# Edge chunks of a graph layer: destination sums in one fp32r pass, source one-hots on GpSimd, chunk groups spread over eighteen tiles

### What does this kernel compute?

```python
def gps_layer(x, src, dst, edge_weight, ...):      # x [1250, 1024], 40000 edges sorted by dst
    xn = layernorm(x)
    # graph part
    w_out, w_in = segment_sum(edge_w, src), segment_sum(edge_w, dst)
    deg_out, deg_in = clip(segment_sum(1, src), 1), clip(segment_sum(1, dst), 1)
    c   = edge_w * rsqrt(w_out[src] * w_in[dst])
    msg = (xn * rsqrt(deg_out)[:, None])[src] * c[:, None]
    agg = segment_sum(msg, dst) * rsqrt(deg_in)[:, None]
    gnn = relu(agg @ W + b)
    # linear attention over 16 heads, then 8 experts, top 2, with SwiGLU
    x = x + gnn + linear_attention(xn)
    return x + moe(layernorm(x))
```

### What does the change do?

The destination one-hot is written as fp32r, and its matmul has four columns (1, the weight rounded to fp32r, the rest of the weight, 1) and is one pass instead of the fp32 form. The two parts of the weight come from GpSimd, which also writes the source one-hots, one instruction a chunk. VectorE writes the four destination one-hots of a group in one instruction, ahead of the group's four adds, and then adds; its loop is a turn of two groups as before. ScalarE's and TensorE's code for the groups is unrolled. The 104 groups are spread evenly over the 144 steps of the last eighteen y tiles, one after every step or second step, and none comes after the last tile. A block has 130 columns instead of 129. The y read-back has three buffers instead of four, at another place; the offsets are loaded later, and empty chunk slots hold -1 instead of 0.

```diff
-GT0 = 3
-GL = (NGR - 2) // (2 * NT - GT0) // 2
-BW = 129
+YB = 3
+GT0 = 2
+BW = 130
...
+        ohd = at(CST + 6656, [128, 2, CG, 128], FR, "ohd")
         ohs = at(CST + 10752, [128, 2, CG, 128], F32, "ohs")
-        assert NCH * 16 <= 6656 and CST + 14848 <= EBO - 4096
+        offs = at(CST + 14848, [1, NCH], I32, "offs")
+        wfr = at(A + 80000, [128, 2, CG, 4], FR, "wfr")
+        assert NCH * 16 <= 6656 and CST + 14848 + NCH * 4 <= EBO - 4096
...
-        yraw = at(RAW, [TT, 4, D], F32, "yraw")
+        yraw = at(SL + 20480, [TT, YB, D], F32, "yraw")
...
-            sp.wait_ge(offs_st, 16)
-            sp.dma_start(offs[:, :], offs_d.rearrange("(o k) -> o k", o=1)).then_inc(offs_in, 16)
...
             load_group(7)
+            sp.wait_ge(offs_st, 16)
+            sp.wait_ge(place_ok, NBLK)
+            sp.dma_start(offs[:, :], offs_d.rearrange("(o k) -> o k", o=1)).then_inc(offs_in, 16)
...
+        steps_y = 8 * (2 * NT - GT0)
+
+        def groups_after(n, s):
+
+            at_ = 8 * (n - GT0) + s
+            return [k for k in range(NGR) if k * steps_y // NGR == at_]
...
-            def weighted(p, n):
-
+            def weighted(k):
+
+                p = k % 2
+                act.wait_ge(ohd_ok, k + 1)
+                act.copy(mvt[:, p, :, TT:TT + 2], rl[:, k * CG:(k + 1) * CG, 2:4]).then_inc(act_step, 1)
                 for c in range(CG):
-                    if c % 2 == 0:
-                        act.wait_ge(ohd_ok, n * 2 + (1 + c // 2))
-                        act.copy(mvt[:, p, c:c + 2, TT:TT + 2], rl[:, bass.ds(n * CG + c, 2), 2:4]).then_inc(act_step, 1)
-                    act.activation(mvt[:, p, c, 0:TT], ohd[:, p, c, 0:TT], ACT.Copy,
-                                   scale=rl[:, bass.ds(n * CG + c, 1), 2]).then_inc(mv_ok, 1)
+                    act.activation(mvt[:, p, c, 0:TT], ohd[:, p, c, 0:TT].bitcast(F32), ACT.Copy,
+                                   scale=rl[:, k * CG + c, 2:3]).then_inc(mv_ok, 1)
 
             act.wait_ge(phiq_ok, 24)
             for n in range(2 * NT):
-                if n >= GT0:
-                    with act.Fori(0, GL) as it:
-                        for p in range(2):
-                            weighted(p, it * 2 + (2 * GL * (n - GT0) + 2 + p))
+                for j in range(8 if n >= GT0 else 0):
+                    if n == NT - 1 and j < 7:
+                        split_hi(7, s0_hi, slots=(j,))
+                    for k in groups_after(n, j):
+                        weighted(k)
                 if n == NT - 1:
-                    split_hi(7, s0_hi)
+                    split_hi(7, s0_hi, slots=(7,))
                 act.wait_ge(proj, HG * UNITS + n + 1)
...
+            steps.then(nc.gpsimd.memset(wfr[:, :, :, :].bitcast(F32), 1.0))
+            pool.wait_ge(rl_in, 16)
+            for k in range(NGR):
+                if k >= 2:
+                    pool.wait_ge(ch_mm, k - 1)
+                w = rl[:, k * CG:(k + 1) * CG, 2:3]
+                steps.then(nc.gpsimd.tensor_copy(wfr[:, k % 2, :, 1:2], w))
+                nc.gpsimd.tensor_tensor(wfr[:, k % 2, :, 2:3], w, wfr[:, k % 2, :, 1:2].bitcast(F32), ALU.subtract).then_inc(wfr_ok, 1)
+                for c in range(CG):
+                    nc.gpsimd.tensor_scalar(ohs[:, k % 2, c, 0:TT], iota[:, :], rl[:, k * CG + c, 0:1], None, ALU.is_equal).then_inc(ohs_ok, 1)
...
-            def one_hots(p, n, k):
-
-                a, oh, done = ((1, ohd, ohd_ok), (0, ohs, ohs_ok))[k // 2]
-                h = k % 2
-                v.tensor_tensor(oh[:, p, 2 * h:2 * h + 2, 0:TT], iota[:, None, :].broadcast_to([128, 2, TT]),
-                                rl[:, bass.ds(n * CG + 2 * h, 2), a:a + 1].broadcast_to([128, 2, TT]), ALU.is_equal).then_inc(done, 1)
+            def one_hots(p, k):
+
+                v.tensor_tensor(ohd[:, p, :, 0:TT], iota[:, None, :].broadcast_to([128, CG, TT]),
+                                rl[:, bass.ds(k * CG, CG), 1:2].broadcast_to([128, CG, TT]), ALU.is_equal).then_inc(ohd_ok, 1)
 
             off_regs = [dve.alloc_register(f"off{k}") for k in range(2 * CG)]
 
-            def offsets(n):
-
-                dve.reg_load(off_regs, offs[0:1, bass.ds(n * CG, 2 * CG)])
+            def offsets(k):
+
+                dve.reg_load(off_regs, offs[0:1, bass.ds(k * CG, 2 * CG)])
                 return [nc.snap(r, min_val=0, max_val=(NB - 1) * BW) for r in off_regs]
 
-            def add_blocks(p, n, at_, more=True):
-
-                dve.wait_ge(ch_mm, n + 1)
+            def add_blocks(p, k, at_, more=True):
+
+                dve.wait_ge(ch_mm, k + 1)
+                if more:
+                    one_hots(p, k + 2)
                 for c in range(CG):
                     blk = adj[:, bass.ds(at_[CG * p + c], BW)]
-                    dve.wait_ge(adj_sum, n * CG + (2 * CG + c))
-                    v.tensor_tensor(blk, blk, P[0:TT, 4 + 2 * p + c // 2, (c % 2) * BW:(c % 2 + 1) * BW], ALU.add).then_inc(adj_sum, 1)
-                    if more:
-                        one_hots(p, n + 2, c)
+                    dve.wait_ge(adj_sum, k * CG + (2 * CG + c))
+                    v.tensor_tensor(blk, blk, P[0:TT, 4 + 2 * p + c // 2, (c % 2) * 256:(c % 2) * 256 + BW], ALU.add).then_inc(adj_sum, 1)
 
             for p in range(2):
-                for k in range(4):
-                    one_hots(p, p, k)
-            for k in range(2 * NT - GT0):
-                if k + GT0 == NT:
+                one_hots(p, p)
+            dve.wait_ge(offs_in, 16)
+            half = sum(len(groups_after(n, j)) for n in range(GT0, NT) for j in range(8)) // 2
+            for lo_, hi_ in ((0, half), (half, NGR // 2 - 1)):
+                if lo_:
                     split_lo(7, s0_hi, s0_lo)
-                with dve.Fori(0, GL) as it:
-                    at_ = offsets(it * 2 + 2 * GL * k)
+                with dve.Fori(lo_, hi_) as it:
+                    at_ = offsets(it * 2)
                     for p in range(2):
-                        add_blocks(p, it * 2 + (2 * GL * k + p), at_)
+                        add_blocks(p, it * 2 + p, at_)
             at_ = offsets(NGR - 2)
             for p in range(2):
                 add_blocks(p, NGR - 2 + p, at_, more=False)
...
-            steps.then(v.tensor_reduce(nrm[:, 3, :], a4[:, :, :, TT + 3], X, ALU.add))
+            v.tensor_reduce(nsc[:, 0, :], a4[:, :, :, TT + 3], X, ALU.add)
+            steps.then(v.tensor_reduce(nrm[:, 3, :], a4[:, :, :, TT + 4], X, ALU.add))
+            steps.then(v.tensor_tensor(nrm[:, 2, :], nrm[:, 2, :], nsc[:, 0, :], ALU.add))
...
-            def chunk_group(p, n):
-                pe.wait_ge(adj_sum, n * CG + CG)
+            def chunk_group(k):
+
+                p = k % 2
+                pe.wait_ge(adj_sum, k * CG + CG)
+                pe.wait_ge(wfr_ok, k + 1)
                 for c in range(CG):
-                    pe.wait_ge(ohs_ok, n * 2 + (1 + c // 2))
-                    pe.wait_ge(mv_ok, n * CG + (c + 1))
-                    b, a = 4 + 2 * p + c // 2, (c % 2) * BW
-                    mm(P[0:TT, b, a:a + TT + 2], ohs[:, p, c, 0:TT], mvt[:, p, c, 0:TT + 2], start=True, stop=True)
-                    ins = mm(P[0:TT, b, a + TT + 2:a + BW], ohd[:, p, c, 0:TT], mvt[:, p, c, TT:TT + 2], start=True, stop=True)
+                    pe.wait_ge(ohs_ok, k * CG + c + 1)
+                    pe.wait_ge(mv_ok, k * CG + (c + 1))
+                    b, a = 4 + 2 * p + c // 2, (c % 2) * 256
+                    mm(P[0:TT, b, a + TT + 1:a + TT + 5], ohd[:, p, c, 0:TT], wfr[:, p, c, :], start=True, stop=True)
+                    ins = mm(P[0:TT, b, a:a + TT + 2], ohs[:, p, c, 0:TT], mvt[:, p, c, 0:TT + 2], start=True, stop=True)
                 ins.then_inc(ch_mm, 1)
 
             for n in range(2 * NT):
                 g, i = n // NT, n % NT
                 if n >= 4:
                     pe.wait_ge(g_evac, n - 3)
+
                 def between(s, n=n):
 
-                    if n >= GT0 and 1 <= s <= 2 * GL:
-                        k = 2 * GL * (n - GT0) + s - 1
-                        chunk_group(k % 2, k)
-                ins = row_tile(P[0:TT, n % 4, :], i, 6 + g, i == 0, i == NT - 1, between)
+                    for k in groups_after(n, s):
+                        chunk_group(k)
+
+                ins = row_tile(P[0:TT, n % 4, :], i, 6 + g, i == 0, i == NT - 1, between if n >= GT0 else None)
                 ins.then_inc(proj, 1)
                 if i == NT - 1:
                     pe.wait_ge(proj, HG * UNITS + n + 1)
                     pe.nop().then_inc(w_used, 1)
-            for p in range(2):
-                chunk_group(p, NGR - 2 + p)
```

More of the change, by code:

```diff
@@ L168, in build @@
         lower = at(take(500), [TT, TT], F32, "lower")
-        offs = at(take(NCH * 4), [1, NCH], I32, "offs")
         stats = at(take(48), [TT, 2, 6], F32, "stats")
@@ L189, in build @@
         pk = at(take(8 * BC), [TT, 2, BC], F32, "pk")
-        o = max(o, CST + 17600)
         t_b = at(take(4096), [128, 2, SC], F32, "t_b")
```

(35 more changed lines are left out.)

### What does the profiler show before the change?

One profiled execution on the slowest core, in us unless ns is written; L12 is line 12 of the kernel. 1 busy time (PEld: TensorE's weight loads), 2 busy tenths in 40 slices (PEclk: granted clock), 3 DMA queues, 4 the chain that ended last, 5 costly groups with the idle time before them and its releaser, 6 DMA issues.

```text
span 1676.6 us, 25491 instructions
## 1 busy us (share of the span) xinstructions
PE 1455.0 (87%) x7996; PEld 1258.7 (75%) x7996; DVE 964.1 (58%) x2373; ACT 463.8 (28%) x1185; POOL 569.9 (34%) x474
## 2 busy tenths in 40 slices
PE   2489999879988899999987999760999999999996
PEld 2367888757878699899975777630988987987984
DVE  7956556556453578888886555394165355346341
ACT  2112011212021255655552000102143333334220
POOL 1788888888887000000001111025031231231210
PEclk9999999989999889999998999755999999999998
DMA  4222022222022300000017333307175584584541
GB/s 144 63 65 53 3 52 34 54 44 53 3 52 34 120 13 14 17 17 20 13 33 195 119 126 98 124 1 221 47 229 139 145 243 135 159 235 147 157 123 33
DMA packets 70969, 149.98 MB, mean 89 GB/s; under 512 B 20291, under 2 KB 30699, under 8 KB 70890
## 3 DMA queue, kind: packets, MB, share of 16 engines
q1 hardware_dynamic: 45281, 108.63, 20.8%
q0 software_dynamic: 23600, 38.82, 11.0%
q10 hardware_dynamic: 2009, 1.51, 0.3%
HBM read 116.24 MB, written 34.91 MB: 90 GB/s over the span
## 4 chain that ended last, share of the span: by engine, by line
PE 74%; DVE 13%; DMA 5%; issue 4%; ACT 1%; POOL 1%; DVEq 1%; ACTq 0%; SPq 0%; POOLq 0%; PEldq 0%
PE P L1193 20%; PE P L1194 19%; PE P L1195 19%; PE P L1326 7%; PE P L1327 3%; PE P L1413 1%; PE P L1372 1%; DMA yraw<-y_d 1%; DMA bq<-bqkv 1%; DVE s_lo L790 1%; PE P L1258 1%; DVE hits L1113 1%; PE P L1218 1%; PE P L1272 1%; DMA attn_d<-sa 1%
## 5 line engine op out<-in xcount | busy, mean ns | idle before, releaser
L663 POOL DMA_INDIRECT rec_d<-rec,place_e x320 | 404.5, 1264 | 136.8 <-issue 136.8
L1193 PE MATMUL P<-s_hi,xt_hi 128*125 128x512 f32 x480 | 206.3, 430 | 7.9 <-DVE s_lo L790 7.9
L1194 PE MATMUL P<-s_lo,xt_hi 128*125 128x512 f32 x480 | 194.1, 404 | 0.0
L1195 PE MATMUL P<-s_hi,xt_lo 128*125 128x512 f32 x480 | 193.5, 403 | 0.0
L674 POOL TENSOR_TENSOR xt<-xt,at 125x1024 f32<-125x1024 f32 x10 | 24.0, 2397 | 478.6 <-DMA at<-attn_d 478.6
L1326 PE MATMUL P<-mvt,ohs 128*125 128x127 f32 x832 | 180.2, 308 | 5.1 <-DVE ohs L944 4.7
L1193 PE MATMUL P<-ex_hi,s_hi 128*128 128x392 f32 x512 | 176.7, 345 | 5.3 <-PE P L1195 5.3
L1194 PE MATMUL P<-ex_lo,s_hi 128*128 128x392 f32 x512 | 175.2, 342 | 0.0
L1195 PE MATMUL P<-ex_hi,s_lo 128*128 128x392 f32 x512 | 174.6, 341 | 0.0
L725 POOL DMA_INDIRECT out<-arow,places_tok x32 | 41.3, 1289 | 336.2 <-DVE arow L1164 330.9
L960 DVE TENSOR_TENSOR adj<-adj,P 125x129 f32 x416 | 118.2, 284 | 58.1 <-PE P L1327 35.8
(11 more groups left out here) (226 smaller groups left out, 2881.3 us busy)
## 6 DMA issues: line engine op xcount, KB each, us to landing
raw<-wmain SPq DMA_DIRECT2D x32, 512.0 KB, 5.4
raw<-wpre SPq DMA_DIRECT2D x32, 512.0 KB, 5.3
raw<-wgate SPq DMA_DIRECT2D x32, 512.0 KB, 4.3
raw<-wpost SPq DMA_DIRECT2D x32, 512.0 KB, 4.6
rec_d<-rec,place_e POOLq DMA_INDIRECT x320, 2.6
attn_d<-sa SPq DMA_DIRECT2D x8, 625.0 KB
xin<-x SPq DMA_DIRECT2D x10, 448.0 KB
y_d<-t_b SPq DMA_DIRECT2D x20, 224.0 KB
```

Of the source, the lines that this page charges most:

```text
L663: pool.indirect_dma_start(out=rec_d, out_offset=bass.IndirectOffsetOnAxis(ap=place_e[:, k:k + 1], axis=0), in_=rec[:, k, :], in_offset=Non ...
L1193: mm(out, lh, rh, start=first, stop=False)
L1194: mm(out, lh, rl_, start=False, stop=False)
L1195: return mm(out, ll, rh, start=False, stop=last)
```

### How long did it take before?

| | |
|---|---|
| time, median of 3 (lowest to highest) | 1687.91 us (1677.53 to 1695.84) |
| the profiled execution, its time / its span | 1678.33 us / 1676.6 us |
| busy in the span | TensorE 1455.0 us (87%), VectorE 964.1 (58%), GpSimd 569.9 (34%), ScalarE 463.8 (28%) |
| first chunk matmul / last copy of a y tile out of PSUM | 586.5 us / 872.5 us |
| 587 to 720 us, 133 us | TensorE 128.96 busy, VectorE 103.64, ScalarE 74.47, GpSimd 0.00 |
| 720 to 873 us, 153 us | TensorE 152.67 busy, VectorE 124.47, ScalarE 88.44, GpSimd 0.00 |
| GpSimd: affine select of 125x125 fp32 / add of 125x1024 fp32 | 290 ns / 2397 ns |
| y read back and split, 877.4 to 906.0 us | five rounds of a load, ScalarE and VectorE on the chain |

### What happened to the run time?

| | before | changed |
|---|---|---|
| time, median (lowest to highest) | 1682.72 us (1674.83 to 1695.84) | 1716.30 us (1708.44 to 1720.79) |
| the profiled execution, time / span | 1678.33 / 1676.6 us | 1708.44 / 1706.7 us |
| first chunk matmul / end of the last copy of a y tile | 586.5 / 873.1 us | 578.8 / 906.9 us |
| that stage | 286.6 us | 328.1 us |
| from there to the end | 803.5 us | 799.9 us |

A forecast was written before the change was run, and what follows sets the result against it. VectorE was taken to bound the chunk stage at 273 us (51 turns of 5.2 us and the weight split), ending 12 us earlier; less about 2 us for the y reload, 10 to 12 us gained: 1676 us, range 1652 to 1694.

The forecast's parts named there:

- VectorE binds: Chunk stage: VectorE sets the pace at 2.06 us a group, against about 1.6 us a group for GpSimd.
- If GpSimd and VectorE slow each other: Chunk stage: either engine needs 3.0 us a group, stage 312 us, kernel about 1715 us; slower by over 1% 0.16.
- A turn becomes 5.2 us: VectorE's loop: two groups of 2.06 us plus 1.1 us for register load and branch, from 5.33 us before.
- forecast stage of 273 us: Chunk stage on VectorE: 51 turns of 5.2 us and the weight split.
- One of four pairs, 46 us of TensorE time: Chunks on TensorE: one of four load-and-matmul pairs goes, 0.11 us a chunk, an estimated 46 us.
- Most of it turns into waits: Chunk stage: most of TensorE's saved 46 us becomes waits for VectorE's adds; last evacuation 12 us earlier.
- bound upwards: Chunk stage: VectorE adds that overlap better would leave TensorE's own 250 us, kernel 1657 us.
- The reload with three buffers gives back 2 us: y reload after the stage: three buffers instead of four lose about 2 us of the gain.
- Starting a tile earlier buys little: Start of the chunk stage: little gain from an earlier start, because VectorE is ready only near 583 us.

The follow-up runs named there:

- the four experiments: Changed kernel with source one-hots off GpSimd (1681.56 us), destination ones off VectorE (1680.45), source ones split two and two (1691.98), or all on VectorE between adds (1670.93).

### Why was the prediction wrong?

**The measured outcome.** The kernel became 1.9% slower because GpSimd was given the source one-hots and cannot make them as fast as the chunks need them. The four of a group with the splitting of the weight take it 3.13 us; before, the chunks had moved at about 2.63 us a group in the steady stretches, with TensorE busy all the time. GpSimd was busy for 95% of the chunk stage, from the first chunk to the last copy of a y tile out of PSUM, which grew from 287 to 328 us. With the source one-hots taken off GpSimd, and all the rest of the change in place, the stage fell by 34 us to 294 us and the kernel to 1682 us, level with the one before.

**"VectorE binds."** The forecast took VectorE as the engine that sets the pace of the new stage; GpSimd bound instead, and this is the step that failed. The forecast gave GpSimd 1.6 us a group, because a select over 125 columns had taken 290 ns. The compare with a per-partition value over the same 125 columns takes 602 ns in the median and starts every 0.57 us at best. At that speed alone a group is 2.75 us: with the destination one-hots taken off VectorE, so that they could not disturb GpSimd, it ran at just that pace and the stage was 293.6 us, still 7 us longer than before.

**"If GpSimd and VectorE slow each other."** The forecast named this as the way to the other side and priced it at 3.0 us a group, a stage of 312 us and a kernel of 1715 us, but gave slower by over 1% a chance of 0.16. That 1716 us came is in part luck. The larger part of GpSimd's 3.13 us is its own 2.75, not 1.6 slowed to 3.0, and the stage was 16 us longer than the 312 priced. The waiting is the smaller part: of 693 ns for a one-hot, 77 are the wait for VectorE's one-hots (616 ns with those left out), 0.3 to 0.4 us a group; with them left out the stage was 34 us shorter. The Trainium skill, SBUF — State Buffer, section "Who interferes with whom", says that a VectorE instruction with two SBUF inputs contends with a GpSimd instruction that reads SBUF, and that one with at most one SBUF input does not. The trace agrees: GpSimd's one-hots took 989 ns when they began in VectorE's one-hots or weight splits and 599 ns when they began in its adds, of whose two inputs one is in PSUM.

**"A turn becomes 5.2 us."** The forecast of VectorE's loop, a turn of two groups, was near. With the source one-hots off GpSimd VectorE did bind; a group took 2.06 us, as forecast, and the turn 5.36 us in the first half of the stage and about 5.55 in the second, against 5.25 at the steady pace before. The forecast stage of 273 us should have been 294 us: the turns were 13 us longer, and some 8 us at the start and the end of the stage, outside of the turns, were not in the sum. So the sum would have missed even without GpSimd: the rearranged VectorE loop does not go faster than the old one. It saved the time of the source one-hots and gave it back as waits between adds that had been filled before. With all one-hots back on VectorE, between the adds, the turn was 5.20 us: shorter, though VectorE did more in it (busy 228 us in the stage instead of 183).

**"One of four pairs, 46 us of TensorE time."** Right in size: with the pass cheaper and all one-hots on VectorE a chunk took TensorE 0.33 us instead of 0.44, 46 us for 416 chunks. **"Most of it turns into waits."** Right as well, and shown by the same run: TensorE kept the cheaper pass, VectorE turned in 5.2 us, the stage took 282.7 us, 4 us less than before, and the kernel 0.5% less (ratio 0.9951, 0.9917 to 0.9984). Of 46 us about 4 reached the stage, which now also holds the two groups that had come after the last tile, and 8 reached the kernel (1670.93 against 1679.04 us). The forecast's bound upwards, TensorE's own 250 us, does not follow from its terms: 183 less 46 plus 103 is 240 us. No run came near either.

**"The reload with three buffers gives back 2 us."** Near, if read as a loss of 2 us of the 12 gained. From the end of the last copy out of PSUM to the end of the last split of y it took 33.6 us against 32.9, and 33.8 to 34.4 in the four experiments, which have three buffers too. **"Starting a tile earlier buys little."** Right: the first chunk came 14.2 us after the first clearing of the edge matrix, against 13.9 before.

**Left open.** Why the turns of the rearranged loop are 0.2 us longer in the second half of the stage was not tried, nor what shortens the rest of the kernel by 4 us or more, nor whether a single GpSimd instruction for four one-hots would be cheaper than four.

### What carries over to other kernels?

Before work goes to an idle engine, find the price of that same operation there, at that size; a row of another operation with as many columns can be off by two, and the idle engine then becomes the slowest. In a stage where two engines run level, a cut on one is worth only the distance to the other: here 46 us of TensorE time became 4 in the stage and 8 in the kernel. And an instruction that stands between two dependent ones may be free, because it fills the wait of the second; moving it away then saves less than its duration.

### What did the runs show of the hardware?

A GpSimd compare of 128 x 125 fp32 against a per-partition scalar took 592 to 621 ns undisturbed and started every 0.57 to 0.60 us, while instructions of 4 columns took about 200 ns and a select of 125 x 125 took 290 ns. The Trainium skill, GPSIMD Engine Reference, section "Engine selection", calls one-input elementwise operations roughly line-rate. Here 125 columns cost twice the select, and VectorE compares 500 columns in 680 ns, so the measurement decides otherwise for this operation.

The wait is mostly one-sided. GpSimd's one-hots grew from about 600 to 989 ns. Of VectorE's 104 one-hots of 500 columns, the 41 that began in the first 200 ns of a GpSimd one-hot took 742 ns on average, and the 63 others 684 ns (679 ns when GpSimd made no one-hots).

An add of PSUM into the edge matrix, 129 columns, took 0.20 us from its start to the next instruction's where VectorE had a one-hot behind it. In the changed kernel the adds, of 130 columns, stand back to back, each waiting for the one before, and start every 0.42 us.
